# Channel mix of a four-layer transformer: where the mix is scaled, and when its squares are taken

### What is the reference?

```python
x = x + _L1_attn_ref(_layernorm(x, axis=-1), ...)
x = x + _L1_ffn_ref(_layernorm(x, axis=-1), L1_ffn_W_r, L1_ffn_W_k, L1_ffn_W_v, L1_ffn_mu_r, L1_ffn_mu_k)
...
def _L1_ffn_ref(x, W_r, W_k, W_v, mu_r, mu_k):
    x_prev = jnp.concatenate([jnp.zeros((B, 1, C), x.dtype), x[:, :-1, :]], axis=1)
    xr = mu_r * x + (1.0 - mu_r) * x_prev
    xk = mu_k * x + (1.0 - mu_k) * x_prev
    r = jax.nn.sigmoid(jnp.einsum('btc,dc->btd', xr, W_r))
    k = jnp.einsum('btc,dc->btd', xk, W_k)
    k_act = jnp.square(jax.nn.relu(k))
    return r * jnp.einsum('btc,dc->btd', k_act, W_v)
```

### What does the change do?

The multiplication of the current rows by mu moves from VectorE to ScalarE. ScalarE does it in the last part of the second layer's attention, two activations (Copy with a scale) behind each chunk's copy of the norm, and writes straight to the mix's place in work. VectorE keeps the fused multiply-add with the previous rows, in place. The square of a chunk, with its copy of a small weight product, is issued behind the mix of the next chunk and no longer behind all mixes.

```diff
+        scaled = sem("scaled")
...
-                norm(k, 0)
-                norm(k, 1)
-                norm(k, 2)
-                deviations(k, 3)
-                norm(k, 3)
+                for c in range(NC):
+                    if c == NC - 1:
+                        deviations(k, c)
+                    norm(k, c)
+                    if L.n == 1:
+                        act.wait_ge(s["pv_done"], K * PAIRS)
+                        act.wait_ge(s["acc_ready"], L.NS * PAIRS)
+                        act.wait_ge(yt_ready, k * NC + c + 1)
+                        for m in range(2):
+                            act.activation(work[:, 4 * m + c, :], yv[:, c * CH:(c + 1) * CH], ACT.Copy,
+                                           scale=mu[:, m:m + 1]).then_inc(scaled, 1)
...
             def channel_mix():
                 for c in range(NC):
-                    dve.wait_ge(yt_ready, 3 * NC + c + 1)
-                    cur = yT[:, 1 + c * CH:1 + (c + 1) * CH]
                     prev = yT[:, c * CH:(c + 1) * CH]
                     for m in range(2):
-                        link(dve.tensor_scalar(mixed[:], cur, mu[:, m:m + 1], None, ALU.mult))
-                        t1 = mixed[:]
-                        dve.scalar_tensor_tensor(work[:, 4 * m + c, :], prev, mu[:, 2 + m:3 + m], t1,
+                        dve.wait_ge(scaled, 2 * c + m + 1)
+                        dve.scalar_tensor_tensor(work[:, 4 * m + c, :], prev, mu[:, 2 + m:3 + m], work[:, 4 * m + c, :],
                                                  ALU.mult, ALU.add).then_inc(mix_ready, 1)
-                        dve.wait_ge(mix_ready, 2 * c + m + 1)
-                for c in range(NC):
-                    dve.wait_ge(kr_ready, c + 1)
-                    dve.tensor_tensor(work[:, 4 + c, :], work[:, 12 + c, :], work[:, 12 + c, :], ALU.mult).then_inc(k_ready, 1)
-                    if c < 3:
-                        l2_weight(c)
+                    if c:
+                        squares(c - 1)
+                squares(NC - 1)
                 for c in range(NC):
                     mixed_in(c)
+
+            def squares(c):
+                dve.wait_ge(kr_ready, c + 1)
+                dve.tensor_tensor(work[:, 4 + c, :], work[:, 12 + c, :], work[:, 12 + c, :], ALU.mult).then_inc(k_ready, 1)
+                if c < 3:
+                    l2_weight(c)
```

More of the change, by code:

```diff
@@ L349, in program @@
         wt = work[:, 8:12, :]
-        mixed, wtmp = oN, oN
+        wtmp = oN
         small = over[:].rearrange("p m (n t e) -> p (m n) t e", t=NT, e=E_EXP)
@@ L434, in program @@
                              "mo_psum"))
-        l2_psum, l2_ready, lo_psum, lo_used = (
-            sem(s) for s in ("l2_psum", "l2_ready", "lo_psum", "lo_used"))
+        l2_psum, l2_ready, lo_psum = (
+            sem(s) for s in ("l2_psum", "l2_ready", "lo_psum"))
         gam_in, gam_psum, wm_ready, wT_psum, wT_ready = (
```

### What did one profiled run look like?

How to read it: one execution, slowest core, us unless ns; L and a number is a source line. 1 busy time by engine, 2 the same in 40 slices (tenths; PEclk the granted TensorE clock), 3 DMA queues, 4 the chain that set the end, 5 groups by cost and what they waited for, 6 DMA issues and landing times.

```text
span 3739.9 us, 66447 instructions
## 1 busy us (share of the span) xinstructions
PE 3581.6 (96%) x24699; PEld 2094.2 (56%) x24699; DVE 2840.0 (76%) x5615; ACT 2347.0 (63%) x4045; POOL 476.7 (13%) x534
## 2 busy tenths in 40 slices
PE   5999999999999998999999997899999999999999
PEld 3555555555555544565655655355555555555555
DVE  6787878878787776777777766578787777778784
ACT  4666666666666646666666652566666666666664
POOL 2000000000000023223233221000000000000000
PEclk9999999999999998999999997899999999999999
DMA  1000000000000000000000000000000000000000
GB/s 50 8 9 11 10 9 11 9 8 13 7 8 10 7 14 7 16 12 16 16 13 14 11 16 3 20 8 10 8 13 9 8 12 8 9 11 8 7 10 15
DMA packets 43784, 43.19 MB, mean 12 GB/s; under 512 B 16226, under 2 KB 30442, under 8 KB 43210
## 3 DMA queue, kind: packets, MB, share of 16 engines
q1 hardware_dynamic: 43466, 38.95, 3.4%
HBM read 36.45 MB, written 1.69 MB: 10 GB/s over the span
## 4 chain that ended last, share of the span: by engine, by line
PE 87%; DVE 6%; ACT 2%; issue 2%; SPq 1%; DMA 1%; POOL 1%; DVEq 0%; POOLq 0%
PE ps L607 83%; DVE over L1452 1%; PE ps L978 1%; DVE wexp L1452 1%; PE ps L989 1%; SPq L522 1%; DMA auxQ<-mrow 1%; DVE V L1360 1%; PE ps L914 0%; DVE stats L1348 0%; ACT over L1150 0%; PE ps L1015 0%; ACT wexp L1150 0%; SPq L478 0%; DVE acc L1429 0%
## 5 line engine op out<-in xcount | busy, mean ns | idle before, releaser
L1429 DVE TENSOR_TENSOR acc<-acc,work 128x1024 f32<-128x1024 f32 (+2 forms) x1152 | 1390.3, 1207 | 63.6 <-ACT work L1135 19.1
L607 PE MATMUL ps<-work,V 128*64 128x512 f32 (+3 forms) x5376 | 1233.0, 579 | 0.0
L607 PE MATMUL ps<-Qh,Kh 64*128 64x512 f32 (+3 forms) x2688 | 865.3, 483 | 22.9 <-DMA auxQ<-mrow 9.6
L1132 ACT ACTIVATE work<-ps 128x512 f32<-128x512 f32 (+1 forms) x1344 | 791.5, 589 | 92.0 <-PE ps L607 87.1
L1452 DVE CUSTOM_DVE_ANT_0 over<-ps,over,mpart 128x512 f32<-128x512 f32 (+3 forms) x642 | 423.2, 697 | 498.3 <-PE ps L607 490.1
L1135 ACT ACTIVATE work<-ps 128x512 f32<-128x512 f32 (+1 forms) x1344 | 797.6, 593 | 0.0
L607 PEld LDWEIGHTS ps<-work,V 128*64 128x64 f32 x5376 | 448.8, 137 | 541.5 <-issue 444.3
L607 PE MATMUL ps<-Qh,Kl 64*128 64x512 f32 (+3 forms) x2688 | 734.0, 388 | 0.0
L607 PE MATMUL ps<-Ql,Kh 64*128 64x512 f32 (+3 forms) x2688 | 729.1, 384 | 0.0
L607 PE MATMUL ps<-auxQ,auxK 64*128 64x512 bf16 (+3 forms) x2688 | 721.8, 381 | 0.0
L1117 ACT ACTIVATE over<-ps 128x1024 f32<-128x1024 f32 (+1 forms) x321 | 315.9, 984 | 575.6 <-PE ps L607 575.6
(11 more groups left out here) (193 smaller groups left out, 2908.6 us busy)
## 6 DMA issues: line engine op xcount, KB each, us to landing
rden<-inverse_sums SPq DMA_DIRECT2D x186, 128.0 KB, 2.9
auxQ<-mrow SPq DMA_DIRECT2D x384, 1.0 KB
wqk<-in_wqk SPq DMA_DIRECT2D x24, 128.0 KB, 2.4
dcomp<-rden SPq DMA_DIRECT2D x186, 2.0 KB
wv<-in_wv SPq DMA_DIRECT2D x24, 64.0 KB, 2.2
inverse_sums<-rcomp SPq DMA_DIRECT2D x93, 4.0 KB, 1.3
work<-in_mlp_w SPq DMA_DIRECT2D x1, 1024.0 KB
work<-in_c_aux SPq DMA_DIRECT2D x1, 1024.0 KB, 4.7
```

The lines of the kernel that those rows point to most:

```text
L607: return pe.matmul(o, w, m, start=start, stop=stop, skip_group_check=True)
L1132: act.activation(work[:, 2 * e, q0:CH], ps[:, b, q0:CH], ACT.Exp, scale=L.scale)\
L1429: dve.tensor_tensor(o, o, work[:, slots[two]:slots[two] + 2, q0:CH], ALU.add).then_inc(s["acc_ready"], 1)
```

### How long did it take before?

| | |
|---|---|
| median of 3 runs | 3741.59 us (3740.0 to 3746.48) |
| the profiled execution's own time | 3741.66 us |
| its span | 3739.9 us |
| granted TensorE clock, share of full | 0.984 |
| busy share PE / DVE / ACT / POOL | 96% / 76% / 63% / 13% |
| the channel mix, first mix to last square | 2257.5 to 2277.9 us of the span |

### Faster or slower?

Run time stayed within half a per cent, down by 0.16%.

| | before | after |
|---|---|---|
| median of 16 runs | 3743.28 us (3740.0 to 3746.64) | 3737.68 us (3734.71 to 3739.97) |
| the profiled execution's own time | 3741.66 us | 3734.71 us |
| its span | 3739.9 us | 3733.0 us |
| granted TensorE clock, share of full | 0.984 | 0.985 |

The ratio is 0.9984, with a 95% interval of 0.9978 to 0.9991: the kernel became faster by 5.6 us.

A forecast was written before the change was run, and what follows sets the result against it. A chain through VectorE, ScalarE and TensorE up to the last square was taken to bound the stage; that square starting at about 2272.0 instead of 2277.24 gains 5.2 us, giving 3736.4 us, range 3731 to 3740.5.

The forecast's parts named there:

- the last square hands on its gain to the rest of the kernel: Behind the last square: VectorE is busy without a break, so the kernel gains whatever the last square gains.
- the first products would start 0.9 us earlier: Start of the channel mix: the first mixes are ready at 2259.2, 0.9 us earlier.
- TensorE would stay at full clock for chunks 2 and 3: Chunks 2 and 3 on TensorE: no gap over 1 us, so a pair of products takes about half as long.
- the way to a slower kernel: Chunks 2 and 3: mixes queue behind squares, TensorE stays at low clock, 3.6 us per pair; kernel takes 3744 us.
- the last square would start 5.2 us earlier: End of the stage: the last square starts at about 2272.0 instead of 2277.24, 5.2 us gained.
- the time of a chunk on TensorE: TensorE: chunk 2 ends at 2268.1, then the W_v product of chunk 1, then chunk 3 to 2271.3.
- ScalarE's eight copies would delay nothing by over 0.5 us: ScalarE ahead of the mixes: eight copies of some 0.6 us, mostly in waiting time, delay nothing by over 0.5 us.
- the mixes of chunk 2 wait for the first square: VectorE: square 0 and its copy end at 2264.4, mixes of chunk 2 follow until 2266.0, when TensorE starts chunk 2.

### Why was the prediction right, and where a step of it was not?

The main cause of the gain is that TensorE no longer stands still in the middle of the channel mix. Before, it waited 3.30 us for the small weight copy that VectorE made only behind all eight mixes and the first square, and then did chunk 2, the third of the four, at its low clock. After, it is busy without a gap to the end of its product for chunk 3.

All times of the stage are read from one mark, the start of the last four token statistics ahead of the channel mix, to the start of the last square, for each execution comes to the stage at a slightly different time. That is 22.82 us before and 17.00 after. The 5.82 us of the stage, along TensorE's time in the two traces:

- The standstill of TensorE: 3.30 us.
- The clock behind it: 1.81 us (from the end of the standstill to the last square, or in the kernel after from the end of W_k's product of chunk 1: 8.33 us before, 6.52 after). Filling the standstill with products that nobody reads, and changing nothing else, gained 1.66 us, with a granted clock of 1.00 where it had been 0.50 during chunk 2's products and 0.78 over the whole stretch.
- An earlier start: from the first mix to TensorE's first product 2.63 us before, 1.46 after, 1.17 us less. Two scalings, 0.51 and 0.52 us from start to start, make 1.03 of it.
- Against it: the first part of TensorE's work took 5.67 us instead of 5.48 (0.19 us, more of it at the low clock), and ScalarE's scalings delayed the deviations of the last chunk, by which VectorE's first mix came 3.35 us behind the mark and not 3.08 (0.27 us).

3.30 + 1.81 + 1.17 - 0.19 - 0.27 = 5.82. This is a sum of times and not of causes: before, VectorE set the pace up to the weight copy, so the earlier start alone would only have made the standstill longer. Seen from VectorE, the three terms 3.30, 1.17 and -0.19 are one: the time from the first mix to the point at which TensorE could go on past chunk 1 fell from 11.41 to 7.13 us, by 4.28. On the whole kernel the medians gave 5.6 us, ratio 0.9984.

Point by point. That the last square hands on its gain to the rest of the kernel, since VectorE is busy from there on: right in the result, though VectorE is not busy without a break to the end. VectorE has no wait for 33.48 us behind the last square, in both kernels, and then waits 12.72 us (11.96 after) for TensorE. The gain was 5.82 us in the stage and 5.6 in the medians. That the first products would start 0.9 us earlier: right, 5.71 us behind the mark before and 4.81 after. That TensorE would stay at full clock for chunks 2 and 3: right, 1.00, and with it the way to a slower kernel, which needed the low clock for every pair of products, did not come about. That the last square would start 5.2 us earlier: it was 5.6 by the spans' own clock and 5.82 from the mark. The term set too large is the time of a chunk on TensorE: the forecast had 3.2 us from the end of chunk 2's products to the end of chunk 3's, and it took 2.87, which is the 0.3 us by which the last square came earlier than forecast. The forecast of 3736.4 us stood on a time before of 3741.59 us, the median of three runs; over sixteen it is 3743.28, and the kernel after took 3737.68.

That ScalarE's eight copies would delay nothing by over 0.5 us: right in the result (0.27 us). The reason given, that ScalarE mostly waits there, was true of the kernel before (busy for 1.90 of the 7.70 us from 2250.40 to 2258.10), but the copies use that time up: after, ScalarE is busy for 5.66 of the 6.00 us from 2250.68 to 2256.68, and the chain of waits runs through it. Each copy was put at the ReLU's 0.60 us, and it took 0.715.

The Trainium skill, in "ScalarE: Activation LUTs", section "What ACT_TABLE_LOAD costs", says that each operand read per partition through a pointer, as the scale is here, adds about 93 ns to an activation. An estimate from that page's figures is 186 + 0.833 x 512 + 93 = 706 ns; the trace agrees, with 707 to 723 ns.

Where the account of the mechanism falls short is the order. The prediction let the mixes of chunk 2 wait for the first square and took their end, 2266.0, as the start of chunk 2 on TensorE. The times came out so: the mixes ended at 2266.07, and TensorE took up chunk 2 at 2266.12. But TensorE's own work in front, a small weight product and the W_v product of chunk 0, which the forecast did not count there, ended at about the same time (2266.28 by the chain of waits). That the two came together was luck, and the new order, by which the mixes queue there, was no gain. With the scalings moved to ScalarE and the old order of the squares kept, the stage gained 5.69 us of the 5.82 (whole kernel 0.9983, 0.9974 to 0.9992): the eight mixes then take 5.38 us and are all done before the ReLU of chunk 0 ends. The 0.13 us between the two is a longer stay at the low clock in the first part (5.91 us instead of 5.67); behind it the old order was faster by 0.11 us (6.41 instead of 6.52). The prediction saw the right time for the whole and did not see that one half of the change brings it.

The two halves do not add up: moving the scalings alone gained 5.69 us, the new order alone 3.27 us (0.9992, 0.9983 to 1.0001), both 5.82. They take away the same standstill. The new order alone leaves waits of 1.08 and 0.28 us for mixes that still cost 1.3 us each. That it gained with the same sixteen operations on VectorE shows that the gain does not need less work on VectorE; what counts is when the first square and the weight copy are issued.

Left open: the 1.3 us by which the profiled executions differ behind the last square. From there to the end it was 1462.7 us before, 1461.3 after, 1461.4 with the scalings moved alone, 1462.7 with the new order alone and 1464.1 with the gap filled, and the medians do not need it. 0.76 us of the 1.3 lie in the first products of the next feed-forward block: they took 8.72 us before, with a granted clock of 0.80, and 7.96 after, with 0.88 (9.42 us with the gap filled). Whether the change has a part in when the clock rises there, or only chance, no run shows.

### What carries over to other kernels?

When an engine makes all of a batch before it serves the first consumer of a later step, look for the engine that stands still for that step: the price is its wait and, on TensorE, the time at the low clock behind it. Two changes that remove the same wait are not worth their sum; run each alone before keeping both. Here the new order could have been left out: with the scalings moved alone the kernel took 3736.72 us, with both 3737.68, which their scatter covers. In a stage of 20 us of a kernel of 3740, read the gain from the stage, from a mark ahead of it, for the totals scatter by more than the share in question (6.6 us in sixteen runs before, for a gain of 5.6).

### What did the runs show of the hardware?

TensorE's low clock followed a standstill of 3.30 us, not at its end but within the work behind it: the clock granted was 1.00 during the standstill, 0.95 in the first 1.28 us after it and 0.50 in the next 3.31 us. With the standstill filled with products it stayed at 1.00. Waits of 1.08 and 0.28 us, in the kernel with the new order alone, did not bring it down either (1.00). The Trainium skill, in "TensorE: Matmul & The Clock Gate", section "What's actually happening", has two levels only, 1.2 and 2.4 GHz; the rows agree, as the same eight-part product took 1.92 to 2.07 us at the one and 1.06 at the other.

VectorE started fused operations 0.66 us apart when none waited for the one before it (5.38 us for eight, of 0.742 us each). Before, the square started 0.79 us after the last fused operation, for which VectorE waited (2267.17 to 2267.96). From the two an estimate of such a wait of VectorE on itself, which the change drops, is 0.13 us. The scaling took 0.49 us where the fused operation on the same 128x512 values took 0.75. By the Trainium skill, "VectorE: DVE Perf Modes", section "Mode 2×_2P — use both read ports for one tensor", an operation with one tensor as input can read it through both ports and give two results a cycle, which a second tensor excludes. The two durations point that way, though 0.49 is two thirds of 0.75 and not half, and no run here tells it from other reasons.
